# Ten Q and K projection pieces computed as split products with a turn, the pieces reordered, and three given rows fetched to all partitions

**Trace summary.** How to read it: one execution, slowest core, us unless ns; L and a number is a source line. 1 busy time by engine, 2 the same in 40 slices (tenths; PEclk the granted TensorE clock), 3 DMA queues, 4 the chain that set the end, 5 groups by cost and what they waited for, 6 DMA issues and landing times.

```text
span 151.5 us, 2492 instructions; the slowest of 8 cores (149.0 to 151.5 us)
## 1 busy us (share of the span) xinstructions
PE 145.2 (96%) x980; PEld 129.5 (85%) x980; DVE 79.8 (53%) x119; ACT 72.5 (48%) x154; POOL 17.7 (12%) x23
## 2 busy tenths in 40 slices
PE   5999999999999999999999999999998999999992
PEld 5579997989899869987998899889987997788861
DVE  0123028884336591864573386256048899813572
ACT  3130435626167855815671774184316999530110
POOL 2013000195030030003000200300400000000100
PEclk9999999999999999999999999999999999999999
DMA  4999999999999999999999999999999700000001
GB/s 105 165 279 375 316 319 342 364 328 318 329 346 361 334 341 359 333 325 337 329 332 351 344 324 320 352 326 341 321 324 350 277 17 2 0 0 0 4 0 69
DMA packets 7645, 39.26 MB, mean 259 GB/s; under 512 B 1233, under 2 KB 1489, under 8 KB 3538
## 3 DMA queue, kind: packets, MB, share of 16 engines
q1 hardware_dynamic: 7634, 39.10, 77.5%
HBM read 38.84 MB, written 0.26 MB: 258 GB/s over the span
## 4 chain that ended last, share of the span: by engine, by line
PE 75%; DMA 13%; ACT 4%; DVE 3%; issue 2%; SPq 1%; DVEq 0%; ACTq 0%
PE bank L430 31%; DMA ffn_w<-in_w_lora_b 8%; PE bank L464 8%; PE bank L456 8%; PE bank L458 7%; DMA raw<-in_weights 5%; PE bank L518 4%; PE bank L504 4%; PE bank L353 3%; PE bank L539 2%; ACT high L612 2%; PE bank L363 1%; PE bank L384 1%; ACT probs L631 1%; DVE ot_lo L768 1%
## 5 line engine op out<-in xcount | busy, mean ns | idle before, releaser
L744 DVE TENSOR_TENSOR low<-raw,high 128x1024 fp32r<-128x1024 f32 x32 | 39.4, 1256 | 17.9 <-ACT high L612 17.8
L612 ACT CAST high<-raw 128x1024 fp32r<-128x1024 f32 x32 | 32.4, 1046 | 11.0 <-DMA raw<-in_weights 7.1
L430 PE MATMUL bank<-ctx_raw,raw 128*128 128x128 f32 x256 | 32.6, 285 | 0.3 <-DMA raw<-in_weights 0.3
L430 PEld LDWEIGHTS bank<-ctx_raw,raw 128*128 128x128 f32 x256 | 31.6, 200 | 0.9 <-issue 0.5
L430 PE MATMUL bank<-cross_t,raw 128*128 128x128 f32 x256 | 30.1, 275 | 0.0
L430 PEld LDWEIGHTS bank<-cross_t,raw 128*128 128x128 f32 x256 | 29.5, 192 | 0.2
L335 POOL TENSOR_TENSOR bias<-bias,mask_add 128x512 f32<-128x512 f32 x8 | 11.2, 1406 | 64.3 <-DMA bias<-in_pos_bias 64.3
L631 ACT ACTIVATE probs<-probs,neg_max 128x128 f32<-128x128 f32 x32 | 12.5, 393 | 3.5 <-DVE neg_max L755 3.5
L456 PE MATMUL bank<-high,ctx_hi 128*128 128x512 f32 x32 | 14.1, 441 | 0.0
L458 PE MATMUL bank<-high,ctx_lo 128*128 128x512 f32 x32 | 12.6, 395 | 0.0
L456 PE MATMUL bank<-high,ot_hi 128*128 128x512 f32 x28 | 11.5, 412 | 0.2 <-DVE ot_lo L768 0.2
(11 more groups left out here) (125 smaller groups left out, 168.1 us busy)
## 6 DMA issues: line engine op xcount, KB each, us to landing
raw<-in_weights SPq DMA_DIRECT2D x31, 1024.0 KB, 17.4
bias<-in_pos_bias SPq DMA_DIRECT2D x8, 256.0 KB, 15.6
raw<-in_weights SPq DMA_DIRECT2D x2, 512.0 KB, 7.9
ffn_w<-in_w_base SPq DMA_DIRECT2D x1, 1024.0 KB, 18.3
qkv_w<-in_w_qkv SPq DMA_DIRECT2D x1, 768.0 KB, 7.7
ffn_w<-in_w_routed SPq DMA_DIRECT2D x1, 272.0 KB, 9.2
ctx_raw<-in_ctx_t SPq DMA_DIRECT2D x1, 256.0 KB, 2.8
x_rows<-in_x SPq DMA_DIRECT2D x1, 256.0 KB, 7.5
```

The source lines that it names most:

```text
L430: ins = pe.matmul(to[:, cols(head)], raw[s][:, C * c + P * head:C * c + P * (head + 1)], of[:, cols(c)], start=c == 0 and head == 0, stop= ...
L612: act.copy(high_part[n % HIGH_RING][:, at], raw[i % RAW_RING][:, at]).then_inc(hi_ready, 1)
L744: dve.tensor_tensor(low_part[s][:, at], raw[s][:, at], high_part[n % HIGH_RING][:, at].bitcast(F32), ALU.subtract).then_inc(lo_ready, 1)
```

**Timings so far.**

- time, median of 3 runs: 152.42 us (152.11 to 152.65)
- profiled execution: its own time, span of the slowest core: 153.41 us, 151.5 us
- spans of the 8 cores: 149.0 to 151.5 us
- HBM read over the span: 38.84 MB
- `high` casts on ScalarE (L612): 32 of 1046 ns, 32.4 us
- copies out of PSUM to `qt` (L625): 8 of 587 ns, 4.7 us
- first half of the first K piece: lands and starts on TensorE at 8.99 us

**Task.**

```python
x = x + attn(layernorm(x), Wqkv, bqkv, Wo, bo)          # one head, width 128
# cross attention to ctx (128 x 512), 32 heads of width 128, f32 weights:
xn = rmsnorm(layernorm(x)) * ln_weight
h_q = (xn  @ w_q.T).reshape(b, lq, 32, 128)             # w_q, w_k, w_v: 4096 x 512
h_k = (ctx @ w_k.T).reshape(b, lk, 32, 128)
h_v = (ctx @ w_v.T).reshape(b, lk, 32, 128)
score = softmax(where(mask, h_q h_k^T + position_bias, -inf))
x = layernorm(x) + (score h_v) @ w_out.T + x            # w_out: 512 x 4096
# last layer: base product plus a routed product of rank 16 (8 experts, the best 2)
x = x + layernorm(x) @ base_W.T + 2 * sum_e gate_e (layernorm(x) @ lora_A[e]) @ lora_B[e]
```

**Change tried.** Q1 to Q7, K1, K5 and K6 become split pieces. A split piece comes out with the rows on the partitions, so it is copied to a buffer `taken`, its four 128x128 blocks are transposed on TensorE (`turn`), and VectorE copies the result to `qt` or `kt`. The cross rows get a `cross_hi` and `cross_lo` for this. The pieces have another order, with the O pieces later, and the lists of TensorE, ScalarE and VectorE are written anew. The weights of the last layer are fetched from piece 21 on instead of 25. Three given rows (b_v, b_o, ln_w), before fetched as one row of 4.5 KB and spread to 128 partitions by TensorE with copies by ScalarE, are fetched repeated for all partitions (590 KB written), behind piece 1.

```diff
 PIECES = [
-    ("K", 0), ("K", 1), ("V", 0), ("K", 2), ("V", 1), ("Q", 0), ("V", 2), ("K", 3), ("Q", 1), ("V", 3), ("O", 0),
-    ("K", 4), ("Q", 2), ("V", 4), ("O", 1), ("K", 5), ("Q", 3), ("V", 5), ("O", 2), ("K", 6), ("Q", 4), ("V", 6),
-    ("O", 3), ("K", 7), ("Q", 5), ("V", 7), ("Q", 6), ("Q", 7), ("O", 4), ("O", 5), ("O", 6), ("O", 7),
+    ("K", 0), ("K", 1), ("V", 0), ("K", 2), ("V", 1), ("Q", 0), ("Q", 1), ("K", 3), ("V", 2), ("V", 3), ("Q", 2),
+    ("K", 4), ("V", 4), ("Q", 3), ("K", 5), ("Q", 4), ("V", 5), ("K", 6), ("Q", 5), ("O", 0), ("O", 1), ("Q", 6),
+    ("O", 2), ("O", 3), ("V", 6), ("Q", 7), ("K", 7), ("O", 4), ("O", 5), ("V", 7), ("O", 6), ("O", 7),
 ]
...
-NATIVE = frozenset([("K", 0), ("K", 1), ("K", 2), ("K", 3), ("K", 4), ("K", 5), ("K", 6), ("K", 7), ("Q", 0), ("Q", 1), ("Q", 2), ("Q", 3), ("Q", 4), ("Q", 5), ("Q", 6), ("Q", 7)])
+NATIVE = frozenset([("K", 0), ("K", 2), ("K", 3), ("K", 4), ("K", 7), ("Q", 0)])
...
+TURNS = [piece for piece in SPLIT if piece[0] in "QK"]
+TURN = {piece: t for t, piece in enumerate(TURNS)}
...
-FFN_FROM = 25
+FFN_FROM = 21
...
 TENSOR_ORDER = [
-    ("warm_up", 6, False), ("given",), ("project", "K", 0, 0), ("warm_up", 5, True), ("own_rows",),
...
-    ("project", "O", 4, 0), ("scores", 7), ("ffn_ones",), ("project", "O", 4, 1), ("project", "O", 4, 2),
-    ("turn_probs", 6), ("project", "O", 5, 0), ("project", "O", 5, 1), ("weigh", 6), ("turn_probs", 7),
-    ("project", "O", 5, 2), ("weigh", 7), ("project", "O", 6, 0), ("project", "O", 6, 1), ("project", "O", 6, 2),
-    ("last",), ("ffn",),
+    ("warm_up", 10, False), ("project", "K", 0, 0), ("warm_up", 5, True), ("own_rows",), ("project", "K", 0, 1),
...
+    ("project", "V", 7, 2), ("turn_probs", 7), ("project", "O", 6, 0), ("project", "O", 6, 1), ("weigh", 7),
+    ("project", "O", 6, 2), ("ffn_ones",), ("last",), ("ffn",),
 ]
...
 VECTOR_ORDER = [
...
+    ("low", 24, 1), ("low", 25, 0), ("normalise", 7), ("weigh", 6), ("low", 25, 1), ("ffn_sums",), ("weigh", 7),
+    ("almost",), ("ffn",),
 ]
...
+        taken = [sb(f"taken{i}", [P, C]) for i in range(2)]
...
-            sp.dma_start(given_row[:, :], given_rows[:, 2 * P:]).then_inc(given_loaded, 16)
...
             fetch(1)
+            sp.dma_start(given[:, :], given_rows[:, 2 * P:].to_broadcast([P, P + 2 * C])).then_inc(given_loaded, 16)
             fetch(2)
...
-                return PRODUCT_BANK[PRODUCT[kind, g] % PRODUCT_RING], ctx_s
+                return PRODUCT_BANK[PRODUCT[kind, g] % PRODUCT_RING], cross_s if kind == "Q" else ctx_s
...
+            def turn(kind, g):
+                t = TURN[kind, g]
+                pe.wait_ge(product_taken, PRODUCT[kind, g] + 1)
+                after(pe, turn_copied, t)
+                if t == 0:
+                    pe.wait_ge(cross_t_ready, 1)
+                turn_blocks(SPARE, taken[t % 2]).then_inc(turned, 1)
...
-            def given_copies():
-                act.wait_ge(given_done, 1)
-                for of, at in GIVEN_PARTS:
-                    ins = act.copy(given[:, at], of[:, 0:at.stop - at.start])
-                ins.then_inc(given_ready, 1)
...
+                    act.copy(cross_s[0][:, :], cross_t[:, :]).then_inc(cross_hi_ready, 1)
...
+                else:
+                    after(act, turned, TURN[kind, g] - 1)
+                    to = taken[TURN[kind, g] % 2]
                 act.copy(to[:, :], PRODUCT_BANK[PRODUCT[kind, g] % PRODUCT_RING][:, :]).then_inc(product_taken, 1)
...
+            def turn(kind, g):
+                dve.wait_ge(turned, TURN[kind, g] + 1)
+                if kind == "Q":
+                    after(dve, scores_done, g - Q_RING + 1)
+                    to = qt[g % Q_RING]
+                else:
+                    after(dve, scores_done, g - K_RING + 1)
+                    to = kt[g % K_RING]
+                dve.tensor_copy(to[:, :], SPARE[:, :]).then_inc(turn_copied, 1)
```

More of the change, by code:

```diff
@@ new lines @@
+    ("warm_up", 10, False), ("project", "K", 0, 0), ("warm_up", 5, True), ("own_rows",), ("project", "K", 0, 1),
+    ("own_qkv",), ("own_scores",), ("project", "K", 1, 0), ("project", "K", 1, 1), ("own_turn",), ("own_weigh",),
+    ("project", "K", 1, 2), ("own_out",), ("project", "V", 0, 0), ("project", "V", 0, 1), ("project", "V", 0, 2),
+    ("project", "K", 2, 0), ("project", "K", 2, 1), ("cross_rows",), ("project", "V", 1, 0), ("project", "V", 1, 1),
+    ("turn", "K", 1), ("project", "V", 1, 2), ("project", "Q", 0, 0), ("project", "Q", 0, 1), ("project", "Q", 1, 0),
@@ new lines @@
+    ("project", "Q", 1, 1), ("scores", 0), ("project", "Q", 1, 2), ("project", "K", 3, 0), ("turn", "Q", 1),
+    ("project", "K", 3, 1), ("scores", 1), ("turn_probs", 0), ("project", "V", 2, 0), ("project", "V", 2, 1),
+    ("weigh", 0), ("project", "V", 2, 2), ("project", "V", 3, 0), ("project", "V", 3, 1), ("project", "V", 3, 2),
+    ("project", "Q", 2, 0), ("turn_probs", 1), ("project", "Q", 2, 1), ("weigh", 1), ("project", "Q", 2, 2),
+    ("project", "K", 4, 0), ("turn", "Q", 2), ("project", "K", 4, 1), ("project", "V", 4, 0), ("scores", 2),
@@ new lines @@
+    ("project", "V", 4, 1), ("project", "V", 4, 2), ("project", "Q", 3, 0), ("project", "Q", 3, 1),
+    ("project", "Q", 3, 2), ("project", "K", 5, 0), ("project", "K", 5, 1), ("turn", "Q", 3), ("turn_probs", 2),
+    ("project", "K", 5, 2), ("project", "Q", 4, 0), ("scores", 3), ("turn", "K", 5), ("weigh", 2),
+    ("project", "Q", 4, 1), ("project", "Q", 4, 2), ("project", "V", 5, 0), ("project", "V", 5, 1), ("turn", "Q", 4),
+    ("project", "V", 5, 2), ("turn_probs", 3), ("scores", 4), ("project", "K", 6, 0), ("project", "K", 6, 1),
@@ new lines @@
+    ("project", "K", 6, 2), ("project", "Q", 5, 0), ("project", "Q", 5, 1), ("turn", "K", 6), ("project", "Q", 5, 2),
+    ("project", "O", 0, 0), ("project", "O", 0, 1), ("turn", "Q", 5), ("project", "O", 0, 2), ("turn_probs", 4),
+    ("project", "O", 1, 0), ("scores", 5), ("weigh", 3), ("project", "O", 1, 1), ("project", "O", 1, 2),
+    ("project", "Q", 6, 0), ("project", "Q", 6, 1), ("project", "Q", 6, 2), ("project", "O", 2, 0), ("turn_probs", 5),
+    ("turn", "Q", 6), ("weigh", 4), ("project", "O", 2, 1), ("project", "O", 2, 2), ("scores", 6),
@@ new lines @@
+    ("project", "O", 3, 0), ("project", "O", 3, 1), ("project", "O", 3, 2), ("project", "V", 6, 0), ("weigh", 5),
+    ("project", "V", 6, 1), ("project", "V", 6, 2), ("turn_probs", 6), ("project", "Q", 7, 0), ("project", "Q", 7, 1),
+    ("weigh", 6), ("project", "Q", 7, 2), ("project", "K", 7, 0), ("turn", "Q", 7), ("project", "K", 7, 1),
+    ("project", "O", 4, 0), ("scores", 7), ("project", "O", 4, 1), ("project", "O", 4, 2), ("project", "O", 5, 0),
+    ("project", "O", 5, 1), ("project", "O", 5, 2), ("project", "V", 7, 0), ("project", "V", 7, 1),
@@ L81 @@
+    ("project", "V", 7, 2), ("turn_probs", 7), ("project", "O", 6, 0), ("project", "O", 6, 1), ("weigh", 7),
+    ("project", "O", 6, 2), ("ffn_ones",), ("last",), ("ffn",),
 ]
 SCALAR_ORDER = [
-    ("ctx",), ("given",), ("own_rows",), ("take", "K", 0), ("own_qkv",), ("own_scores",), ("own_turn",),
-    ("high", 0, 0), ("high", 0, 1), ("own_weigh",), ("take", "K", 1), ("take", "V", 0), ("high", 1, 0),
-    ("high", 1, 1), ("take", "K", 2), ("cross_rows",), ("take", "V", 1), ("high", 2, 0), ("high", 2, 1),
@@ L86 @@
[L86 to L95, removed]
@@ L96 @@
-    ("turn_probs", 6), ("weigh", 6), ("turn_probs", 7), ("weigh", 7), ("ffn",),
+    ("ctx",), ("own_rows",), ("take", "K", 0), ("own_qkv",), ("high", 0, 0), ("high", 0, 1), ("own_scores",),
+    ("own_turn",), ("own_weigh",), ("high", 1, 0), ("high", 1, 1), ("take", "K", 1), ("take", "V", 0), ("high", 2, 0),
+    ("high", 2, 1), ("take", "K", 2), ("cross_rows",), ("take", "V", 1), ("high", 3, 0), ("high", 3, 1),
+    ("take", "Q", 0), ("take", "Q", 1), ("exp", 0), ("high", 4, 0), ("high", 4, 1), ("take", "K", 3), ("high", 5, 0),
@@ new lines @@
+    ("turn_probs", 0), ("high", 5, 1), ("exp", 1), ("take", "V", 2), ("weigh", 0), ("high", 6, 0), ("high", 6, 1),
+    ("take", "V", 3), ("turn_probs", 1), ("high", 7, 0), ("weigh", 1), ("take", "Q", 2), ("high", 7, 1),
+    ("high", 8, 0), ("high", 8, 1), ("take", "K", 4), ("high", 9, 0), ("high", 9, 1), ("take", "V", 4), ("exp", 2),
+    ("high", 10, 0), ("take", "Q", 3), ("high", 10, 1), ("high", 11, 0), ("turn_probs", 2), ("take", "K", 5),
+    ("high", 11, 1), ("high", 12, 0), ("high", 12, 1), ("exp", 3), ("take", "Q", 4), ("high", 13, 0), ("high", 13, 1),
@@ new lines @@
+    ("take", "V", 5), ("turn_probs", 3), ("high", 14, 0), ("high", 14, 1), ("high", 15, 0), ("take", "K", 6),
+    ("exp", 4), ("high", 15, 1), ("take", "Q", 5), ("high", 16, 0), ("high", 16, 1), ("weigh", 2), ("turn_probs", 4),
+    ("high", 17, 0), ("high", 17, 1), ("exp", 5), ("weigh", 3), ("high", 18, 0), ("take", "Q", 6), ("high", 18, 1),
+    ("turn_probs", 5), ("high", 19, 0), ("high", 19, 1), ("weigh", 4), ("high", 20, 0), ("high", 20, 1), ("exp", 6),
```

(91 more changed lines are left out.)

**Predicted.** The prediction took TensorE to bound the kernel where the change acts. From 152.4 us it took 3 us for split pieces and 0.3 us for the start, and added 1 us of new waits: 150.1 us, range 148.0 to 152.8.

**Outcome.** The kernel now needs 1.6% more time.

The changed kernel took 154.71 us (154.23 to 155.55, 4 runs) against 152.38 us (152.11 to 152.65, 4 runs) of the kernel before on the same chip: a ratio of 1.0159, with a 95% interval of 1.0108 to 1.0211. It is slower. The profiled execution took 155.01 us, with spans of 149.4 to 152.2 us on the 8 cores; before, they were 149.0 to 151.5 us. Some executions of these kernels are slower by some per cent, and the ratios and medians here are over the fast runs alone, without the traced run (152.18 us) of the kernel that has the bias fetches moved and one given row.

What follows compares the result with a forecast made beforehand.

Steps and rivals of the forecast that it cites:

- TensorE bounds the kernel, so what a piece costs there is what it costs in time: TensorE, whole kernel: busy for 145.2 of 151.5 us, so time on it is kernel time as long as others keep up.
- Split piece plus turn saves 0.25 to 0.3 us, ten about 3 us: Q and K pieces on TensorE: native 3.5 us against split 2.8 plus transposition 0.44; ten save about 3 us.
- About 1 us of new waits: VectorE in all-split groups, earlier weight need, full DMA engines with 0.6 MB and 1.3 MB more early: about 1 us added.
- The start gives 0.3 us, the spread of the given rows was hidden: Kernel start: one DMA issue ahead of the first half piece goes, the spread hid in that wait; perhaps 0.3 us less.
- The strongest way to the other side: VectorE in the dense groups, 5 us: Dense groups: TensorE waits for `low` parts or turned Q, 0.5 us at ten pieces, 5 us, 154 us; slower: chance 0.14.
- VectorE's busy time: Whole kernel: 20 more `low` operations and ten copies bring VectorE to some 111 us; 20 casts bring ScalarE to some 94.

**Why the prediction was wrong.**

The main cause of the slower time is the DMA queue, at two places. Bias fetches that wait in it and hold up the weights behind them cost 2.9 us, and the given rows fetched repeated for 128 partitions cost 2.7 us; the ten split pieces give back 3.9 us. The kernel went from 152.4 to 154.7 us (ratio 1.0159).

**"TensorE bounds the kernel, so what a piece costs there is what it costs in time."** This held only as long as the DMA queue kept its lead. The DMA engines were as full as TensorE up to 120 us (324 to 348 GB/s in each 20 us from 20 to 120 us on cores 0 and 4), so the kernel had two limits close together. With the work of TensorE cut and the issue of transfers delayed, the second one set the pace. I read the DMA row, and took it as a cost of about 1 us.

**"Split piece plus turn saves 0.25 to 0.3 us, ten about 3 us."** Right as a mechanism. Pieces took 2.80 us and turns 0.43 us, against 3.49 us for a native piece, which is 0.26 us each and 2.6 us for ten. The whole kernel gained more: with the bias fetches moved behind and the given rows as one row, ten split pieces against ten native ones in the same order made 0.9796 against 1.0049 of the time before, 3.9 us, with intervals of 0.6% and 0.2% to either side. With the repeated fetch of the given rows left in, the same splitting gave only 1.2 us (0.9972 against 1.0052). Why the two differ is open.

**"About 1 us of new waits."** This is the step that failed. The waits cost 5.6 us, in two parts: one that I had not looked for, and one that I had priced too low.

- *The order of the queue, 2.9 us.* The fetch of a position bias waits for one of three buffers, and the scores of an earlier group free it. The change moves the Q pieces forward, and the bias fetches are tied to them in the program. The scores don't come earlier by as much. The queue stood for up to 16.2 us at one bias fetch, the DMA rate of one core fell to 249 GB/s in 60 to 80 us, and TensorE stood idle for 2.6 us more than before from 60 to 120 us (mean of 8 cores). With nothing changed but the places of the bias fetches, the ratio went from 1.0159 to 0.9972. With all Q and K pieces native in the same order it went from 1.0249 to 1.0052, so the splitting has no part in it. The diff showed this part: a fetch that waits, moved ahead of the work that releases it, in a queue that it shares.
- *The repeated given rows, 2.7 us.* I counted their 0.6 MB as a small amount. At 335 GB/s that is 1.7 us of the DMA engines, near the start. The rate fell as well while they were fetched, from 332 to 276 GB/s from 12 to 20 us (mean of 8 cores), another 56 x 8 us = 0.45 MB or 1.3 us. The own attention waited for them on six of 8 cores, 3.4 us on core 4. Taken out of the changed kernel with the bias fetches put right, it gave 2.7 us (0.9972 to 0.9796). Done alone in the kernel before, this fetch cost 1.9 us (1.0126). In the new order with all Q and K pieces native it cost nothing measurable (1.0052 and 1.0049), so its price depends on what stands around it, in a way that no run explains.

The 1 us also counted the weights of the last layer fetched earlier, as 1.3 MB. Their three transfers have 1552 KB, 1.6 MB. No run changed them alone, so their price is open; it is part of the 0.5% that the new order costs with native pieces.

**"The start gives 0.3 us, the spread of the given rows was hidden."** The first half piece started at 6.62 instead of 8.67 us on one core, at 8.68 instead of 8.99 us on the slowest ones, and on the mean of 8 cores at 7.5 instead of 8.6 us. So the gain was larger, and was used up in the wait for the given rows. That the spread was hidden was read from the slowest core and holds for three of the 8. On the other five the half piece started at 8.66 or 8.67 us right behind the spread, without a wait for its weights. What replaced the spread was not hidden either: on core 4 the rows now landed at 18.7 us instead of being ready by 10 us.

**"The strongest way to the other side: VectorE in the dense groups, 5 us."** The 154 us that this gave is near the measured time by luck: the direction was right, the engine wrong. With the bias fetches moved, VectorE was busy for 57 of the 60 us from 60 to 120 us, and TensorE still for 59.0. Whatever kept TensorE idle there, VectorE or not, came to 1 us, not 5. VectorE's busy time (some 111 us forecast, 111.3 measured) and ScalarE's (94 and 91.0) were forecast well.

The steps from the kernel before to the changed one, each from one measured kernel to the next: new order with native pieces, the last layer's weights earlier, bias fetches that don't stop the queue and one given row, 1.0049; ten pieces split, 0.9796; given rows repeated, 0.9972; bias fetches in the way, 1.0159. In us that is 0.7 - 3.9 + 2.7 + 2.9 = 2.4.

The Trainium skill, page "DMA: Bandwidth & Descriptors", section "Issuing engines are not separate DMA queues", says that transfers started from the sync, scalar or gpsimd engine run on the same 16 DMA engines, and that a second issuer saves only the time of issuing. Here the issuing engine (SyncE) stood for up to 16.2 us in one wait, much more than the 0.3 us of a bias issue. By that section a bias fetch from another engine would not take bandwidth from the weights in another way than now; no run here tried it.

The Trainium skill, page "DMA: Bandwidth & Descriptors", section "Where 436 GB/s comes from", gives about 358 GB/s as what HBM supplies to one core. The traces agree over 20 us: 324 to 348 GB/s at full DMA share in the kernel before. Over a single slice of 3.8 us the rate was up to 375 GB/s in that kernel, above this figure.

**What to carry to other kernels.**

In a queue that issues in program order, a transfer that waits for a buffer holds up everything behind it, so after each change of the order of work, check for every waiting fetch that what frees its buffer still comes before the queue gets there. Where the DMA share is full, price new transfers by the time the engines need for them and not by their use: here a transfer of 1.7 us by its bytes cost 1.9 us in the old order of the pieces, 2.7 us in the new one with split pieces, and nothing in the new one with native pieces. Where two rows of the profile are full of nines (TensorE and DMA), a change that takes work off the one must be checked for what it does to the other; here the saving came in whole, 3.9 us, with the bias fetches out of the way and the given rows as one row.

**What the runs showed of the hardware.**

- Fetching one HBM row of 4.5 KB repeated for 128 partitions (576 KB) lowered what the DMA engines moved at a full busy share: 267 to 290 GB/s on the 8 cores from 12 to 20 us, against 322 to 339 GB/s without it. In all kernels with this fetch the rate of that window was 254 to 292 GB/s, in all without it 316 to 340 GB/s. Why the engines move less was not tried.
- The first half of the first K piece does not always run at the same speed: on the 8 cores of the changed kernel its 16 matmul records take 2.0 to 3.8 us. On core 4 of the changed kernel, 0.95 us after the last warm-up product, it ran from 6.62 to 8.48 us; in the kernel before, right behind the spread of the given rows, it ran from 8.67 to 12.24 us on the same core, at half the speed. The clock column says 1.00 in both windows, so the trace doesn't show the clock as the reason there. On core 7 of the changed kernel it took 3.75 us, 3.2 us after the last warm-up product, and there the profile shows a granted clock of 0.50 from 8 to 12 us, the lower level of 1.2 GHz. After idle times in between it went either way: 2.02 us on core 1 (2.1 us idle) and 3.76 us on core 5 (2.2 us idle).
- A stand of the issuing queue cost bandwidth only once the fetches in hand had run out. On core 4 of the changed kernel a stand of 16.2 us (27.07 to 43.25 us) left the rate at 342 GB/s, and one of 16.1 us (50.40 to 66.45 us), with five weight fetches issued between the two, brought it down to 125 GB/s from 66 to 70 us.
